# Norms applied on one engine, and a table generation planned beside the first experts

### What is the reference?

```python
x = x + cross_attention(layernorm(x), ctx)      # 16 heads of 8, 77 keys
x = x + moe(layernorm(x))                       # 8 experts, top 2 mask, hidden 512
x = x + text_layer(layernorm(x), ctx)           # see below
x = x + int8_matmul(layernorm(x))               # rows quantized by their abs max

def text_layer(x_text, x_vision):
    # 4 heads, 77 keys: top 32 scores, softmax, mean over heads -> c_t
    x = layernorm(x_text) * (1 + gate * scale_in) + gate * shift_in
    # state-space convolution along the tokens, its kernel K generated from
    # dt, A, C:  powers = exp(dtA * arange(L));  K = 2 * real(sum_n dC * powers)
    y = irfft(rfft(x) * rfft(K))[:L] + x * D_skip
    y = y * (1 + gate * scale_out) + gate * shift_out
    xt = x_text + y
    xt = xt + gelu(layernorm(xt) @ W1 + b1) @ W2 + b2
    return layernorm(xt)

def layernorm(x):
    return (x - mean(x)) / sqrt(var(x) + eps)
```

### What was edited?

Two things. `on_act` goes, and with it the norms that ScalarE applied: those of the text layer (all four sequences), and `ffn`, `out` and `quant` of the first three. They are applied on VectorE by the instruction that the other norms already use. The two small GpSimd instructions that made the bias for ScalarE go too. And the table `ORDER` is another one over the same 1054 steps.

```diff
-def on_act(b, i):
-
-    return i in TEXT or (b < LAST and i in ("ffn", "out", "quant"))
...
 ORDER = """
-H2 S M H S K H2 K H K F2 H3 M F3 K3 H4 K3 H W2 K3 W2 H W H3 K6 H2 W K H4 K3 H2 K H3 W H4 W K3 H4 K4 H4 W5 K2 H W E2 H
-E2 H4 E5 H2 K E3 K3 H K E3 C E3 H E H E5 H C H K2 E3 H E3 C2 K E H E6 H2 C K E3 C E9 H E C E3 C U2 H E K H E2 H E4 C H
-K2 U2 E2 H U E2 H3 E T2 E2 H3 E2 C H2 T3 E H E2 H5 E3 T E T H2 C H2 E2 H3 T2 E H T E C T E2 C H E3 H2 E3 C E6 H2 E3 C2
...
-T O2 E12 T C E O E5 C E O E T3 E2 T C T O T3 C E2 O U C U2 T2 U T2 O T3 O2 U3 T O W2 T10 Z2 T2 Z T3 W Z T Z T Z T Z T
-Z O2 Z W T2 Z3 O5 Z2 W2 O3 Z5 O2 Z O2 Z3 O W O Z3 O3 Z O Z W4 O W3 Z2 O Z2 O Z O Z
+H2 S M H S H3 K F H F2 H F M F K H6 W K H5 W2 K7 H2 W H3 K H K3 W3 H8 K4 H2 W K H2 K3 W H2 W3 H K W2 H K2 H E2 K2 H3
+E2 K H4 E5 K3 E5 K E H3 C K E C E H E4 K3 H E C E H E H E4 H E7 C K E4 C H2 K E H E2 H E H E3 C E2 K3 E2 C E3 H K C E5
+C U E H2 K E U H E2 H E3 K U2 H2 U E H4 T2 E H3 E H2 E2 H3 E H E C E T2 C E H E2 H2 C T3 E2 H T2 E H3 E3 C E8 H2 T2 E
...
+E T4 C E4 O2 C E2 O6 T O E C O2 E4 U4 E O E2 C U E4 C T O2 E3 O3 E2 C E5 C T E5 T2 E C E6 C O U E5 T5 E C O E2 C U O U
+T U2 T U T9 O2 T3 O W2 T2 W U O T2 W T5 Z2 T2 Z T Z2 T W3 Z T Z T Z O2 Z T2 W Z3 O5 Z W2 O3 Z6 O Z O3 Z3 O2 Z3 W2 O3 Z
+O Z W O W Z2 O Z2 O Z O Z
...
-                if kind == "ln_apply" and on_act(b, i):
-
-                    k = norm_of(i)
-                    src = {"ffn": X3b[:], "out": X4[:], "quant": xnorm["out"][:]}.get(k, X[:, b])
-                    act.wait_ge(ln_bias[k], turn(b, i))
...
-                    for t in tiles_of(b, i):
-                        ins = act.activation(normed(i, b)[:, t, :], src[:, t, :], ACT.Identity, bias=nmu[k][:, 1, t:t + 1],
-                                             scale=rstd[k][:, t:t + 1])
-                    ins.then_inc(ln_out[k], 1)
...
-                if kind == "ln_apply" and not on_act(b, i):
+                if kind == "ln_apply":
                     k = norm_of(i)
                     n = turn(b, i)
...
                     pool.tensor_tensor(ve[k][:, r], mv[k][:, r, 1], eps4[:, r], ALU.add).then_inc(ln_ve[k], 1)
-                    if on_act(b, i):
-                        pool.tensor_scalar(nmu[k][:, 0, r], mv[k][:, r, 0], -1.0, 0.0, ALU.mult, ALU.add).then_inc(ln_mu[k], 1)
                     pool.wait_ge(ln_ve[k], turn(b, i))
                     pool.tensor_tensor(rstd[k][:, r], ve[k][:, r], minus_half[:, r], ALU.pow).then_inc(ln_rstd[k], 1)
-                    if on_act(b, i):
-                        pool.wait_ge(ln_mu[k], turn(b, i))
-                        pool.wait_ge(ln_rstd[k], turn(b, i))
-                        pool.tensor_tensor(nmu[k][:, 1, r], nmu[k][:, 0, r], rstd[k][:, r], ALU.mult).then_inc(ln_bias[k], 1)
```

More of the change, by code:

```diff
@@ L235 @@
 ORDER = """
-H2 S M H S K H2 K H K F2 H3 M F3 K3 H4 K3 H W2 K3 W2 H W H3 K6 H2 W K H4 K3 H2 K H3 W H4 W K3 H4 K4 H4 W5 K2 H W E2 H
-E2 H4 E5 H2 K E3 K3 H K E3 C E3 H E H E5 H C H K2 E3 H E3 C2 K E H E6 H2 C K E3 C E9 H E C E3 C U2 H E K H E2 H E4 C H
-K2 U2 E2 H U E2 H3 E T2 E2 H3 E2 C H2 T3 E H E2 H5 E3 T E T H2 C H2 E2 H3 T2 E H T E C T E2 C H E3 H2 E3 C E6 H2 E3 C2
-U2 H E U H E H4 T3 E2 H E2 H2 U E U H E2 C H T2 U E4 U E H T4 E C E2 H2 E3 H T2 E C E6 H T3 E5 T E T E C2 H E2 H E2 H
-E H C E T E2 H E2 T3 E2 T E2 H4 E3 T3 H2 T2 H T C2 E H2 E H2 E3 H4 T E C H4 T E H U2 E3 H3 E2 C H U O U H2 E3 U E H2 O
@@ L241 @@
[L241 to L245, removed]
@@ new lines @@
+C E T E H3 E C E4 H4 C E2 H4 E6 C E3 U2 H E2 T E C E U H E U E T H T2 E5 T2 U E C E2 U E H C E U E T2 E T E3 C T3 E7 C
+H2 E2 H T E3 C E H E2 H T2 E3 C H T E2 T2 E4 C T E2 H3 T4 E2 T2 E2 C H E2 H4 T2 H2 E T U H3 U H3 E2 H3 U2 E C H U H2
+E2 T H T2 E4 C U H3 O2 E8 C T H T E6 C T3 E4 C H T E3 C U2 H6 U O E H O4 E2 H E3 H2 O E2 H T3 E U E2 O E3 H T3 U T2 O
+H C E C H U T5 H O3 T E10 T2 H2 E2 C H C E4 T E T2 H T O E H E6 T2 C T O E H E T E5 C O C T5 E5 C E6 T E O5 H T U E3
+O2 U2 H2 C E2 C O2 E O U H E2 U H U H6 T2 E T2 E H4 O H2 T H E H E H E C E3 O3 E O E4 C H3 E T4 E H3 C E6 C H E5 O E C
@@ L248 @@
+H T2 E2 C U3 E2 T2 E2 H E2 U H4 E2 U E3 H T O T H E2 T3 E T E H E T3 C E O C T8 O E9 O3 E2 T C2 E5 T E4 U T C T E10 T
+E T4 C E4 O2 C E2 O6 T O E C O2 E4 U4 E O E2 C U E4 C T O2 E3 O3 E2 C E5 C T E5 T2 E C E6 C O U E5 T5 E C O E2 C U O U
+T U2 T U T9 O2 T3 O W2 T2 W U O T2 W T5 Z2 T2 Z T Z2 T W3 Z T Z T Z O2 Z T2 W Z3 O5 Z W2 O3 Z6 O Z O3 Z3 O2 Z3 W2 O3 Z
+O Z W O W Z2 O Z2 O Z O Z
 """
@@ L578, in recurrent_layers @@
         minus_half = sb("minus_half", [P, T])
-        nmu = {k: sb("nmu_" + k, [P, 2, T]) for k in LN_KINDS}
-        ln_mu = {k: sem("ln_mu_" + k) for k in LN_KINDS}
-        ln_bias = {k: sem("ln_bias_" + k) for k in LN_KINDS}
         eps4 = sb("eps4", [P, T])
```

### What does the profiler show before the change?

How to read it: one execution, slowest core, us unless ns; L and a number is a source line. 1 busy time by engine, 2 the same in 40 slices (tenths; PEclk the granted TensorE clock), 3 DMA queues, 4 the chain that set the end, 5 groups by cost and what they waited for, 6 DMA issues and landing times.

```text
span 493.2 us, 9302 instructions
## 1 busy us (share of the span) xinstructions
PE 447.0 (91%) x3009; PEld 365.3 (74%) x3009; DVE 367.7 (75%) x1627; ACT 280.0 (57%) x608; POOL 148.1 (30%) x308
## 2 busy tenths in 40 slices
PE   4826789999999999999999999999999999967875
PEld 3314367989869889679978988779789889745764
DVE  5599988745567787738877796797588578689957
ACT  4544975774564664654586566746846644753040
POOL 5920211403010422230152623212515241362122
PEclk9967899999999999999999999999999999995999
DMA  7587600030000031000003100000000000000000
GB/s 206 67 190 200 198 2 2 1 64 3 3 3 1 1 54 13 5 0 1 2 0 53 15 1 4 23 1 1 2 1 2 1 23 1 1 2 0 21 2 21
DMA packets 16180, 14.70 MB, mean 30 GB/s; under 512 B 1211, under 2 KB 14275, under 8 KB 16132
## 3 DMA queue, kind: packets, MB, share of 16 engines
q1 hardware_dynamic: 16132, 14.11, 12.6%
HBM read 8.79 MB, written 1.05 MB: 20 GB/s over the span
## 4 chain that ended last, share of the span: by engine, by line
PE 75%; DVE 15%; ACT 4%; issue 3%; POOL 1%; DMA 1%; DVEq 0%; POOLq 0%; ACTq 0%
PE moe_y L1028 23%; PE moe_h L1016 23%; PE side L1133 3%; PE side L1096 3%; PE side L1072 2%; PE side L1112 2%; PE side L1121 2%; PE side L864 2%; PE side L1052 2%; PE side L926 1%; DVE area L1569 1%; PE side L1155 1%; PE side L942 1%; PE side L964 1%; DVE mx L1476 1%
## 5 line engine op out<-in xcount | busy, mean ns | idle before, releaser
L1287 ACT ACTIVATE HT<-moe_h,W 128x256 f32<-128x256 f32 x256 | 114.9, 473 | 76.2 <-PE moe_h L1016 75.6
L1028 PEld LDWEIGHTS moe_y<-W,HT 128*128 128x128 f32 x1024 | 131.7, 192 | 8.8 <-issue 3.3
L1016 PE MATMUL moe_h<-xnT_moe,W 128*128 128x256 f32 x512 | 135.9, 383 | 0.6 <-ACT HT L1287 0.4
L1028 PE MATMUL moe_y<-W,HT 128*128 128x128 f32 x1024 | 134.5, 275 | 0.0
L1016 PEld LDWEIGHTS moe_h<-xnT_moe,W 128*128 128x128 f32 x512 | 87.6, 191 | 13.7 <-issue 5.0
L1540 DVE SCALAR_TENSOR_TENSOR X<-moe_y,RW,X 128x128 f32<-128x128 f32 x128 | 38.5, 342 | 20.9 <-PE moe_y L1028 20.1
L1569 DVE MATCH_REPLACE8 area<-TOP,area 128x77 f32<-128x77 f32 x192 | 40.6, 223 | 0.0
L1476 DVE TENSOR_REDUCE mx<-side 128x6 f32<-128x462 f32 (+1 forms) x48 | 24.6, 578 | 8.8 <-PE side L926 8.6
L1554 DVE MAX8 TOP<-area 128x8 f32<-128x77 f32 x192 | 31.1, 224 | 0.0
L2003 POOL TENSOR_TENSOR area<-area 128x128 f32<-128x128 f32 x14 | 6.6, 470 | 77.2 <-ACT area L1320 77.2
L1038 PE MATMUL moe_h<-W 128*128 128x256 f32 x112 | 28.6, 405 | 0.0
(11 more groups left out here) (368 smaller groups left out, 848.1 us busy)
## 6 DMA issues: line engine op xcount, KB each, us to landing
W<-in_w SPq DMA_DIRECT2D x8, 512.0 KB, 7.7
QA<-Q SPq DMA_DIRECT2D x24, 128.0 KB, 3.9
X<-in_x SPq DMA_DIRECT2D x4, 256.0 KB, 7.8
KM<-area SPq DMA_DIRECT2D x6, 160.0 KB, 6.1
out_dram<-FO SPq DMA_DIRECT2D x3, 256.0 KB, 2.3
V<-in_vpack SPq DMA_DIRECT2D x1, 579.0 KB, 3.6
area<-in_gpack SPq DMA_DIRECT2D x1, 576.0 KB, 7.7
FW<-in_dftf SPq DMA_DIRECT2D x1, 512.0 KB, 4.7
```

What stands on the lines that cost most here:

```text
L1016: pe.matmul(moe_h[n % 2][:, 0:HS], W1[:, e, c * P:(c + 1) * P], xnT_moe[:, b % 2, h * HS:(h + 1) * HS], start=True, stop=True).then_inc(mo ...
L1028: mm = pe.matmul(moe_y[m % 2][:, t * P:(t + 1) * P], HT[:, m % 2, c, t * P:(t + 1) * P], W2[:, e, c, :], start=(c == 0), stop=(c == HC - 1))
L1287: act.activation(HT[:, m % 2, c, :], moe_h[n % 2][:, 0:HS], ACT.Relu, bias=wc("b1")[:, e * HC + c:e * HC + c + 1]).then_inc(moe_h_ready, 1)
```

### How long did it take before?

| | before |
|---|---|
| time, median of 3 | 496.36 us |
| the profiled execution's own time | 494.94 us |
| its span | 493.2 us |
| TensorE matmul busy | 447.0 us (91%) |
| VectorE busy | 367.7 us (75%) |
| ScalarE busy | 280.0 us (57%) |
| GpSimd busy | 148.1 us (30%) |
| chain that ended last, by engine | PE 75%, DVE 15%, ACT 4%, issue 3% |
| TensorE busy from 0 to 80 us | 52.7 us |
| TensorE busy from 120 to 400 us | 279.7 us |
| TensorE busy from 430 to 460 us | 21.0 us |

### Did it help?

New time over old: 1.0088, so slower.

The changed kernel takes 499.36 us, the median of 5 runs (496.95 to 501.06), for 496.36 us before (5 runs, 494.23 to 497.90). The medians differ by 3.0 us; the ratio is 1.0088, with a 95% interval of 1.0059 to 1.0117, which is slower by 3 to 6 us. Its profiled execution took 496.95 us (span 495.2 us), the fastest of its five, the one of before 494.94 us (span 493.2 us), so the two traces show 2.0 us of the difference. Of the runs further down, one of the 6 with the old front and the new rest and one of the 12 with the waits filled fell into the chip's slower state; the ratios leave them out, and without them the medians are 503.1 and 497.4 us.

What follows compares the result with a forecast made beforehand. VectorE was taken to bind the front (to about 78 us) and the tail, TensorE 80 to 430 us. 496.4 - 6 (front) + 2.4 (tail), near 492, was set to 491.5 us, 8 times in 10 between 485 and 498.

Steps and rivals of the forecast that it cites:

- in the full stretch this costs nothing: From 80 to 430 us, where TensorE is full, the norms moved to VectorE (17.8 us in all) were to cost nothing.
- 2.2 us of table matmuls: One group of 64 table matmuls moves from TensorE's idle time into its full stretch, 80 to 430 us, costing 2.2 us.
- The start: Seven generation steps go behind the first expert, which starts some 8 us earlier; net gain at the front about 6 us.
- The tail: Behind the last expert about ten norms fall where VectorE binds: 3.4 us more, about 1 us back, 2.4 us net.
- The other side: Late VectorE table steps stall the experts behind them and the tail pays 3.4 us: about 500 us; slower by over 0.5%: 0.15.
- The sum: Whole kernel: 496.4 - 6 + 2.4, given as near 492 us, then set to 491.5 us.
- gaps of VectorE: Part of the tail's 2.4 us may find gaps of VectorE, so near 492 us became 491.5 us.

### Why was the prediction wrong?

The prediction was 491.5 us, between 485 and 498 us, and most likely faster; the kernel took 499.4 us for 496.4 us before, slower by 0.9% by the ratio.

- **Main cause.** Applying the norms on VectorE costs 10 us by itself where 2.4 us were forecast: with the old table and all norms on VectorE the kernel took 506.0 for 496.1 us. About 8.5 us of it are the 16 text norms (504.1 us with these alone, for 494.9 us of the kernel before beside it, ratio 1.0171). TensorE waits for them, 3.0 and 1.5 us, and with these alone moved the clock was lower behind both waits. The new table was forecast to gain 6 us and on top of the moved norms gains some 5 us (ratio 1.0088 for 1.0196): its first 210 steps, the front, about 4 us (504.3 us, ratio 1.0165, with the old ones put back), the rest of the table the other 1 to 2 us, within the uncertainty. The split holds for this order of the two halves only. The other way round the new table with the norms left on ScalarE costs 29 us (524.7 us), and moving the norms then takes 25 us off. In the changed kernel's own trace the loss sits between the first and the last expert matmul, a stretch 7.7 us longer where 2.2 us were forecast.
- **The step that failed: "in the full stretch this costs nothing".** It took VectorE's 18 us of norms as load and saw room for it. Room there was: with only the ffn, out and quant norms moved, the stretch from the first to the last expert matmul kept its 347.1 us although VectorE got 8 us busier in it. What costs is mostly the place in the queue. In the old table the first text norm stands right behind `kgen_spec`, which is VectorE's alone; on ScalarE it ran at 126.0 us beside it, on VectorE it started at 132.9 us behind it, and TensorE stood still for 3.0 us. With only the text norms moved the stretch grew by 8.2 us. With the old front and the rest of the new table, which puts five expert steps between `kgen_spec` and that norm, the wait is gone. No run moved that one norm alone to another place of the old table.
- **What the same step left out: the new order behind the front.** The forecast charged the new table 2.2 us of table matmuls in the full stretch and nothing else. It does put six expert steps between `kgen_dft` and `kgen_spec`, and in the changed kernel no wait of the full stretch is for a text norm. But that stretch grew by 7.7 us, from 347.1 to 354.8 us. TensorE is idle in it for 4.8 us, for 0.8 us before, and 4.2 of the 4.8 us are waits for result banks that the attention's steps `attn_out` (ScalarE) and `attn_mul` (VectorE) hadn't emptied yet. These waits are the table's, as they are there with the same lengths when the norms are on ScalarE. With four of the waits filled by expert steps the kernel took 497.5 us, ratio 1.0038 instead of 1.0088; the two intervals overlap a little, and the one trace of that kernel is longer, not shorter, so that this gain is likely and not shown.
- **The start.** Forecast: the first expert some 8 us earlier, less 2.2 us of table matmuls, about 6 us net. Measured: 6.1 us earlier (72.8 for 78.9 us) and 2.2 us of matmuls in the stretch of the experts, so 4 us net. Putting the old front back under the changed kernel's norms cost about 4 us by the ratios (1.0165 for 1.0088), so the mechanism is right and the term was oversized by 2 us. With the norms on ScalarE the same front gains nothing (497.5 us for 496.1 us): TensorE then waits 1.4 us for the text norm, and the clock behind it is lower.
- **The tail.** Forecast: 2.4 us net for ten norms on VectorE. With the old table it was 2.1 us (ffn, out and quant norms alone), and the size was right; with all norms moved VectorE has ten instructions more there and the tail is 2.0 us longer. In the changed kernel the tail is 67.6 us for 67.2 us, but two other profiled executions with the same order of steps there have 68.8 and 70.1 us, so the 0.4 us is the low end.
- **The other side.** The strongest way to a slower time was said to be stalls of TensorE behind VectorE's late table steps. TensorE did stall, and 499.4 us is close to the 500 us given for it, but by luck, as the way was another: no wait in the full stretch goes back to late table work. The nearest, 0.6 us at 88 us, is for the first addition of an expert result; VectorE had caught up by then and idled for 0.5 us at 85 us, and that addition stands behind another one and the statistics of an attention norm.
- **The sum.** 496.4 - 6 + 2.4 is 492.8 and not "near 492"; with the 1.3 us more that were taken off for gaps of VectorE this is small beside the miss.

In the traces the account is: start -6.1 us, table matmuls +2.2, idle time in the full stretch +4.0, other longer busy time there +1.5, tail +0.4, together +2.0 us of span. The other 1.5 us of busy time are in the expert matmuls (`moe_up` 137.2 us for 135.9 us, `moe_down` 134.8 us for 134.5 us, at the same counts); why isn't settled. The timed runs differ by more, 4 us by the ratio. The profiled execution of the changed kernel was the fastest of its five, and its tail was the shortest seen with this order, so the trace is likely to show too little; where the rest lies is open.

### What carries over to other kernels?

When work moves to another engine, price its place in that engine's queue as well as its load: look up what stands directly ahead of it there, and what that waits for. Where a static order is laid out for one placement, order and placement are one change; here each alone cost 2% and 6%, both together 0.9%, so neither may be judged by a run without the other. A wait that is seen in a full stretch can be worth less than its length: in the one trace with 3.6 us of waits filled the idle time came down by 1.0 us, since other waits took their place.

### What did the runs show of the hardware?

VectorE instructions of the same shape took up to 4.4 times as long beside GpSimd. The timeline of the changed kernel where VectorE generates the fourth slice of the tables and GpSimd prepares the third:

```profile
77.90 1.92 POOL L2036 TENSOR_TENSOR area<-area,C 128x512 f32<-128x512 f32 x1 [7.95 <-DVE area L1822]
...
78.83 1.28 DVE L1828 TENSOR_SCALAR area<-area,C 128x512 f32<-128x512 f32 x1
...
79.78 2.09 POOL L2037 TENSOR_TENSOR area<-area,C 128x1024 f32<-128x1024 f32 x1
...
80.03 2.13 DVE L1829 TENSOR_SCALAR area<-area,C 128x512 f32<-128x512 f32 x1
...
82.08 0.74 DVE L1831 TENSOR_SCALAR area<-area,C 128x1024 f32<-128x1024 f32 x1
```

The median of the lines L1828 and L1829 is 0.48 us; here each ends only 0.3 us behind the GpSimd instruction that it overlaps. The Trainium skill, SBUF — State Buffer, section "Who interferes with whom", says that VectorE and GpSimd share a pair of ports, that a `tensor_scalar` can take it in its 2-port modes, and that whoever comes second waits until the first instruction has ended; the trace agrees, 2.13 us for 0.48 us. The loss isn't new, as the kernel before has it too, on other lines, whose other executions took 0.74 and 0.68 us:

```profile
58.45 1.56 DVE L1852 TENSOR_SCALAR area<-area,C 128x1024 f32<-128x1024 f32 x1
...
59.42 2.36 POOL L2064 TENSOR_TENSOR area<-area,C 128x1024 f32<-128x1024 f32 x1
...
59.93 2.39 DVE L1856 SCALAR_TENSOR_TENSOR area<-area 128x512 f32<-128x512 f32 x1
```

The two executions in each kernel lose about 2.5 us (1.28 and 2.13 us for 0.48 us each after, 1.56 and 2.39 us for 0.74 and 0.68 us before).

Single waits of TensorE were in part followed by a lower granted clock though the engine was busy again: with all norms on VectorE, 3.0 us of waiting at 130 us, then 0.66 from 133 to 138 us, between the levels of 1.2 and 2.4 GHz. With only the text norms moved, the wait of 1.5 us had 0.66 from 175 to 180 us; with all norms moved, a wait of the same length had 1.00 there. In the changed kernel, whose longest single wait is 1.8 us, the clock over the whole stretch of the experts stays at 1.00. And two kernels, both with the old front and all norms on VectorE, had a lower clock with no wait ahead of it, here the one with the new rest, TensorE busy for all of both rows:

```profile
83.00:88.00 5.00, 5.00 (x44) 4.22 (x43) 3.97 (x7) 4.12 (x7) 0.00 (x0) 1.00 0.00 2
88.00:93.00 5.00, 5.00 (x71) 4.78 (x69) 3.43 (x13) 3.10 (x9) 2.43 (x4) 0.66 0.01 3
```

64 small table matmuls run from 87.7 to 90.0 us. The kernel before runs them at 88 us too, with the clock at 1.00, so these traces don't say what brings the clock down.
